# Gate diagonals made by ScalarE instead of GpSimd, and router weights laid side by side, in a decoder layer with a scan and eight experts

**Profiler page.** One profiled execution on the slowest core, in us unless ns is written; L12 is line 12 of the kernel. 1 busy time (PEld: TensorE's weight loads), 2 busy tenths in 40 slices (PEclk: granted clock), 3 DMA queues, 4 the chain that ended last, 5 costly groups with the idle time before them and its releaser, 6 DMA issues.

```text
span 254.8 us, 3465 instructions
## 1 busy us (share of the span) xinstructions
PE 216.9 (85%) x1050; PEld 161.5 (63%) x1050; DVE 218.8 (86%) x402; ACT 158.0 (62%) x292; POOL 171.4 (67%) x187
## 2 busy tenths in 40 slices
PE   0897898948778998989979898978797999989992
PEld 0342247824466775768757687867685988878871
DVE  0399999997998999999998999999998599955863
ACT  1645599593786775667646675686677587614530
POOL 3336106998997999976995899785999369423002
PEclk9999769995999999977999999999999999999997
DMA  7991386255265473351514074505070400000001
GB/s 247 386 399 52 100 174 125 84 126 126 78 158 105 70 151 86 96 147 31 146 42 133 0 165 67 100 1 145 22 148 18 123 24 0 21 0 23 22 0 41
DMA packets 21244, 25.37 MB, mean 100 GB/s; under 512 B 1677, under 2 KB 19478, under 8 KB 20968
## 3 DMA queue, kind: packets, MB, share of 16 engines
q1 hardware_dynamic: 20328, 23.98, 35.7%
q10 hardware_dynamic: 898, 1.18, 1.4%
HBM read 23.96 MB, written 1.20 MB: 99 GB/s over the span
## 4 chain that ended last, share of the span: by engine, by line
PE 29%; DVE 19%; issue 5%; ACT 4%; POOL 1%; DVEq 0%; POOLq 0%; ACTq 0%
DVE psS L1054 6%; PE psA L567 3%; PE psA L568 3%; PE psA L574 3%; PE psS L390 3%; DVE prods L1063 3%; PE psS L587 3%; DVE s_wk L1193 3%; PE psA L430 2%; PE psA L565 2%; ACT psS L730 1%; PE psS L615 1%; DVE s_wk L1191 1%; ACT L874 1%; DVE s_x L1103 1%
## 5 line engine op out<-in xcount | busy, mean ns | idle before, releaser
L1340 POOL TENSOR_TENSOR dBu<-Bb,du 128x512 f32<-128x512 f32 x64 | 81.3, 1292 | 14.1 <-DVE psS L1054 14.1
L1054 DVE TENSOR_TENSOR_SCAN psS<-psS,dBu 128x512 f32<-128x512 f32 x64 | 78.0, 1220 | 2.1 <-ACT psS L730 1.8
L730 ACT ACTIVATE psS<-delta,aneg 128x256 f32<-128x256 f32 x128 | 55.2, 470 | 18.9 <-DVE prods L1063 18.7
L1063 DVE TENSOR_TENSOR prods<-psS,Cb 128x512 f32<-128x512 f32 x64 | 43.0, 673 | 0.0
L1350 POOL TENSOR_TENSOR psm<-prods 128x512 f32<-128x512 f32 x31 | 40.3, 1300 | 1.7 <-DVE prods L1063 1.7
L390 PE MATMUL psS<-psm,s_pkC 128*128 128x256 f32 x124 | 33.9, 398 | 3.4 <-POOL psm L1350 3.3
L390 PEld LDWEIGHTS psS<-psm,s_pkC 128*128 128x128 f32 x124 | 23.6, 199 | 8.6 <-POOL psm L1350 4.2
L1315 POOL TENSOR_SCALAR ve<-mv 128x1 f32<-128x1 f32 (+1 forms) x20 | 4.4, 221 | 33.3 <-DVE mv L1085 21.3
L567 PE MATMUL psA<-ew_hi,x2h 128*128 128x512 f32 x60 | 23.8, 397 | 0.0
L568 PE MATMUL psA<-ew_lo,x2h 128*128 128x512 f32 x60 | 23.6, 393 | 0.0
L574 PE MATMUL psA<-ew_hi,x2l 128*128 128x512 f32 x58 | 18.2, 395 | 0.0
(11 more groups left out here) (205 smaller groups left out, 467.3 us busy)
## 6 DMA issues: line engine op xcount, KB each, us to landing
Bb<-bc_rows SPq DMA_DIRECT2D x16, 512.0 KB, 6.7
Cb<-bc_rows SPq DMA_DIRECT2D x16, 512.0 KB, 5.3
prods<-in_ew SPq DMA_DIRECT2D x2, 512.0 KB, 7.9
s_xT<-in_xT SPq DMA_DIRECT2D x1, 1024.0 KB, 10.2
dBu<-in_ew SPq DMA_DIRECT2D x2, 512.0 KB, 11.1
s_x<-in_x SPq DMA_DIRECT2D x1, 1024.0 KB, 13.1
out<-th SPq DMA_DIRECT2D x8, 128.0 KB, 1.7
s_pkC<-in_pkC ACTq DMA_DIRECT2D x1, 577.5 KB, 4.4
```

The costliest lines, as they stand in the source:

```text
L730: ins = act.activation(ring(i)[:, h * S:(h + 1) * S], delta[:, e, b * S:(b + 1) * S], ACT.Exp, scale=aneg[:, n:n + 1])
L1054: dve.tensor_tensor_scan(ring(i), ring(i), dBu[:, s % 2, j * 512:(j + 1) * 512], 0.0, ALU.mult, ALU.add).then_inc(scan_ok, 1)
L1063: dve.tensor_tensor(prods[:, s % 2, j * 512:(j + 1) * 512], ring(i), Cb[:, r % 2, (i % 4) * 512 % TOK:(i % 4) * 512 % TOK + 512], ALU.mult ...
L1340: pool.tensor_tensor(dBu[:, e, cols].rearrange("p (h l) -> p h l", h=2), Bb[:, r % 2, cols].rearrange("p (h l) -> p h l", h=2), du[:, e, b ...
```

**Timings so far.**

| | before |
|---|---|
| median of three runs | 256.58 us (255.39 to 257.1) |
| the profiled execution | 256.65 us |
| its span | 254.8 us |
| TensorE matmuls busy | 216.9 us (85%) |
| VectorE busy | 218.8 us (86%) |
| GpSimd busy | 171.4 us (67%) |
| ScalarE busy | 158.0 us (62%) |

**Task.**

```python
x = _layernorm(x + attention(x))               # 16 heads, keys and values kept for the most important tokens
x = _layernorm(x + selective_scan(ctx_1024, gated by x))   # 16 states, 256 steps
# the last stage, which the change touches:
router_logits = jnp.einsum('bsh,he->bse', x, router_w) + router_b
router_probs = jax.nn.softmax(router_logits, axis=-1)
top_k_probs, top_k_indices = jax.lax.top_k(router_probs, K)      # K = 2 of 8
top_k_probs = top_k_probs / jnp.sum(top_k_probs, axis=-1, keepdims=True)
gates = jnp.einsum('bsk,bske->bse', top_k_probs, onehot)
expert_out = jax.nn.gelu(jnp.einsum('bsh,ehd->ebsd', x, expert_w) + expert_b[:, None, None, :])
combined = jnp.einsum('bse,ebsd->bsd', gates, expert_out)
return jnp.einsum('bsd,df->bsf', combined, out_w) + out_b
```

**Patch.** Two things change. The diagonals of tiles 0 to 5 are made by ScalarE, by four copies of the identity, each scaled by one expert's gate, in place of one product on GpSimd: those of tile r-10 at the end of ScalarE's round r for r = 10 to 14, behind the round's four GELUs and one exponential unit, and those of tile 5 ahead of the GELUs of round 15. And the high and low parts of the router's weights lie side by side in one tile, so that one matmul gives both products, and VectorE adds the two halves with one more addition.

```diff
-        rw_hi = sb("rw_hi", [P, HC, E], F32R)
-        rw_lo = sb("rw_lo", [P, HC, E], F32R)
+        rw_both = sb("rw_both", [P, HC, 2, E], F32R)
+        rw_hi, rw_lo = rw_both[:, :, 0, :], rw_both[:, :, 1, :]
...
                         for xx in (x2h[b % 2], x2l[b % 2]):
-                            for ww in (rw_hi, rw_lo):
-                                i += 1
-                                mm = pe.matmul(dst[:, q * E:(q + 1) * E], xx[:, q, m, :], ww[:, m, :], start=i == 1, stop=i == 4 * HC)
+                            i += 1
+                            mm = pe.matmul(dst[:, 2 * q * E:2 * (q + 1) * E], xx[:, q, m, :], rw_both[:, m, :, :],
+                                           start=i == 1, stop=i == 2 * HC)
...
+            def gate_diagonals(t):
+
+                act.wait_ge(gates_ok, t // 2 + 1)
+                if t >= 2:
+                    act.wait_ge(pmix_mm, pe_mixes(t - 2, 3))
+                for x_ in range(4, E):
+                    ins = act.activation(gdiag[:, t % 2, x_ - 4, :], ident, ACT.Copy, scale=gates[:, t, x_:x_ + 1])
+                ins.then_inc(gdiag_ok, 1)
...
+                if r == 15:
+                    gate_diagonals(5)
                 if r >= FIRST:
                     for q in range(4):
                         gelu(r - 10, q)
...
                 if r < 15:
                     exp_unit(4 * r + 5)
+                if 10 <= r < 15:
+                    gate_diagonals(r - 10)
...
-                dve.tensor_tensor(lg[:, :, :], src[:, 0:2 * E].rearrange("p (q e) -> p q e", q=2),
-                                  s_rb[:, :].unsqueeze(1).to_broadcast([P, 2, E]), ALU.add).then_inc(lg_ok, 1)
+                parts = src[:, 0:4 * E].rearrange("p (q w e) -> p q w e", q=2, w=2)
+                link(dve.tensor_tensor(lg[:, :, :], parts[:, :, 0, :], s_rb[:, :].unsqueeze(1).to_broadcast([P, 2, E]), ALU.add))
+                dve.tensor_tensor(lg[:, :, :], parts[:, :, 1, :], lg[:, :, :], ALU.add).then_inc(lg_ok, 1)
...
-            def gate_diagonals(t):
-
-                pool.wait_ge(gates_ok, t // 2 + 1)
-                if t >= 2:
-                    pool.wait_ge(pmix_mm, pe_mixes(t - 2, 3))
-                pool.tensor_tensor(gdiag[:, t % 2, :, :], ident.unsqueeze(1).to_broadcast([P, 4, P]),
-                                   gates[:, t, 4:E].unsqueeze(2).to_broadcast([P, 4, P]), ALU.mult).then_inc(gdiag_ok, 1)
...
-                if s in (20, 21, 24, 25, 28, 30):
-                    gate_diagonals((20, 21, 24, 25, 28, 30).index(s))
```

More of the change, by code:

```diff
@@ L744, in router_high @@
                 act.wait_ge(L["rw"], 16)
-                act.copy(rw_hi[:, :, :], s_rw[:, :, :])
+                act.copy(rw_hi, s_rw[:, :, :])
                 act.copy(ones2r[:, :], ones2[:, :]).then_inc(hi_ok, 1)
@@ L1377, in _ @@
             pool.wait_ge(hi_ok, 1)
-            pool.tensor_tensor(rw_lo[:, :, :], s_rw[:, :, :], rw_hi[:, :, :].bitcast(F32), ALU.subtract).then_inc(lo_ok, 1)
+            pool.tensor_tensor(rw_lo, s_rw[:, :, :], rw_hi.bitcast(F32), ALU.subtract).then_inc(lo_ok, 1)
             pool.wait_ge(L["bo"], 16)
```

**Predicted.** TensorE and VectorE were taken to share the bound in the expert rounds. 256.6 + 6.6 (waits, last two rounds) + 1.0 (three before) - 1.7 (router) = 262.5 us, range 257.5 to 267.

**Outcome.** Slower: a run takes 7.7% more time than it did.

The changed kernel took 277.01 us (median of four runs, 275.24 to 278.14) where the kernel before took 256.84: the ratio is 1.0772, 95% interval 1.0716 to 1.0828, so 20 us slower. The span of the profiled execution is 273.4 us against 254.8.

A forecast was written before the change was run, and what follows sets the result against it.

The forecast's parts named there:

- The wait itself: Gated sum on TensorE: diagonals ready only at 204.8, so TensorE stands still 3.3 us in each of five rounds.
- The four copies: ScalarE's diagonals, behind the last GELU, table load and exponential unit: 0.3 us per 128-column copy, four make 1.2 us.
- The step that failed: First three rounds: VectorE sets the pace, TensorE idles up to 1.9 of 11 us; of 9.9 us about 1 arrives.
- The router: Third and fourth batch, on the chain: eight matmuls take about 0.84 us where 16 took 1.68; 1.7 us gained together.
- The way to the other side: VectorE, freed of GpSimd's products, shortens rounds; TensorE's wait falls into idle time: 254.5 us; faster by over 1%: 0.12.

**Why the prediction was right in direction and short in size.**

**The main cause.** The change made TensorE wait for work that ScalarE does last in its round: five times 2.4 to 3.3 us, 15.2 us in all, and after four of these waits TensorE's granted clock was low, another 6.8 us by the trace. With the copies made at the same places on ScalarE, but for nobody, the diagonals coming from GpSimd, the kernel took 256.6 us: the copies cost nothing, the dependence on them costs 20. With TensorE kept busy through the wait by matmuls whose result nobody reads, the clock stayed at 1.00 and the kernel took 270.8 us where the change took 277.0.

**The wait itself was foretold well.** The prediction had TensorE stand still for 3.3 us a round, until ScalarE's copies behind the last GELU are done. Measured were 3.2 us in four rounds and 2.4 in the third, where TensorE had one more sum to do ahead of the gated sum. The four copies took 1.26 us instead of 1.2: each takes 0.385, but they overlap. The Trainium skill's page "ScalarE: Activation LUTs", section "What ACT_TABLE_LOAD costs", gives 186 ns and 0.833 ns a column, 93 ns more for a scale read from a tile, and an overlap of 93 ns. By it one copy of 128 columns is an estimated 386 ns and four are 1.27 us; the trace agrees, with 385 ns and 1.26 us.

**The step that failed: how much of the first three waits arrives.** The prediction let only 1 of 9.9 us through, since VectorE set the pace in these rounds and TensorE idled up to 1.9 of 11 us. Even three times 1.9 is 5.7 us and not the 8.9 that were to vanish. In the traces the third gated sum starts at 196.09 us against 185.93, 10.2 us later. Of that, 0.5 was there before the first wait. The three waits are 8.8 us, and the low clock behind the first two adds 3.4. Only 2.7 us were taken up: three older idle times of TensorE in this stretch, 1.33, 0.74 and 1.28 us, shrank to 0.6 in all. With the wait filled, so that the clock stayed at 1.00, the third gated sum came 6.5 us later than before, counted from the matmuls ahead of the first wait: so much the waits alone delay it, and not 1.

The chain of waits, in which each step is followed back to what released it, shows why VectorE gave no more room. Before, it lies on VectorE, but for one operation of GpSimd, from 148 to 177 us, and then on ScalarE and TensorE past the fifth gated sum; so the third one, at 185.93, already stood on the chain through TensorE. In the changed kernel it lies on TensorE and ScalarE alone from 151.4 to 244.0 us. One turn of it, from the turned mix (L607, where TensorE adds VectorE's share, transposed) to the next gated sum (L587), with start us, us, what:

```profile
183.85 0.46 PE psS L607 x4
184.33 0.38 ACT OT L891
184.71 0.78 ACT psS L730 x2
...
187.23 1.28 ACT L874
188.53 1.09 ACT s_xT L874 x2
...
189.75 0.63 PE psA L516 x4
...
192.67 1.28 ACT L730
...
194.84 1.21 ACT gdiag L882 x4
...
196.09 3.25 PE psS L587 x16
```

ScalarE copies the late mix, goes on to exponentials, the table load and the next GELUs, TensorE waits for these, and at the end of the round ScalarE's copies hold up the next gated sum. The two engines make a ring that passes VectorE by. VectorE only came to wait itself: 12.1 us for exponentials in this part, where it had waited 1.8 in the whole kernel before.

**The term that was missing: the clock.** The prediction priced the matmuls after a wait as they ran without one. From the gated sum to the turned mix they took 5.1 us at a mean granted clock of 0.66 to 0.67 in four of five rounds, 3.4 us at 1.00 before. The filled wait shows that this is cause and not company: same wait, no idle time, 1.00 in all five, and 6.2 us less. The Trainium skill's page "TensorE: Matmul & The Clock Gate", section "Why this matters for your kernels", advises against gaps between bursts of matmuls in mid-kernel, as the clock falls back after them; four of the five gaps here agree, at 0.66 and 0.67, and the fifth does not, at 1.00.

**The router.** Foretold were 0.84 us for eight matmuls and 1.7 us gained; they took 0.79, and in round 14 the stretch around the router became 0.90 us shorter. With the changed router alone the kernel took 256.1 us, ratio 0.9977 (0.9950 to 1.0004), so at most about 1 us arrives in the median, and the measurement can't tell it from none.

**The way to the other side.** The prediction held a gain possible, if VectorE ran more freely beside a GpSimd with less to do. In the first of the rounds VectorE's four mixing operations did shrink, from 5.36 us (155.72 to 161.08) to 3.82 us (156.49 to 160.31); then VectorE stood idle for 4.97 us a few operations on. In both kernels with GpSimd's products kept (the changed router alone, the copies for nobody) the four operations took 5.14 us, and in the two others without them (ScalarE's copies put ahead of the round's GELUs, which took 264.8 us in all, and the filled wait) 3.77 and 3.81, so GpSimd's products lengthen them in that round. In the second round they took 2.90 us before and 2.88 after, so the gain is not one of every round. What it would be worth without any longer wait of TensorE was not tried.

**What to carry to other kernels.**

Before moving a small piece of work to an engine with more free time, look at what stands ahead of it in that engine's order and who starts when it ends: the same four copies cost nothing when nobody waited for them, and 20 us when TensorE did. Don't take another engine's high busy share for slack: add up the idle times that could really take up the wait (here 2.7 us), and follow the late result once around the ring of dependences; here it came back to TensorE through ScalarE's order, and the engine with the high share only waited too. And count a wait of TensorE twice, once as the wait and once as the matmuls behind it that may run at the lower clock; here that added 6.2 us to 14.7.

**What was unexpected of the hardware.**

Not every wait brought the clock down: the fifth, 3.21 us long like the second and the fourth, was followed by a stretch at 1.00 and 3.53 us. Nor are the waits for the diagonals the only place of a low clock. In the attention part, which the diagonals don't touch, the kernel before shows 0.50 from 112 to 116 us and 1.00 from 124 to 128, while the kernel with the changed router alone shows 1.00 and 0.50 there. In the kernel before, TensorE was busy 0.94 of the 2 us from 108 to 110, ahead of that low stretch; from 130 to 134 it was busy 2.23 of 4, and the clock stayed at 1.00. Why is left open. The traces also differ ahead of the diagonals: the matmuls that start at 153.63 us before start 0.5 us later in the changed kernel and 1.1 us later with the changed router alone. Whether the clock is the reason is not shown, but such differences are why stretches are better compared inside a trace, and whole times only over several runs.
